# A degree-normalised graph layer on 8 cores: where the direct tiles, the own degrees and the last column sums stand

## What was changed

The turning and weighing of all four direct tiles moves from between tiles 4 and 12 on TensorE to directly behind the column sums, and waits there for the own degrees' inverse, since `turned_block` lies where the turned degrees stood. ScalarE copies the results at tiles 1 to 5 instead of 10 to 18. The own degrees are taken at tile 2 instead of 4, their roots and scaling at tile 3 instead of 5 and 6, the spread of their inverse roots stands behind tile 0 and waits for the last weighed copy; the first z is taken at tile 17 instead of 16. The addition of epsilon is done per pair of tiles instead of per tile. Of the last tile, VectorE sums part 0 alone (2048 columns), ScalarE part 1 alone (1280 columns), and both share part 2, so one addition of sums is left out.

```diff
--- before.py
+++ after.py
@@ -40,18 +40,17 @@
 ACT_COLS = 2176
 LAST_PARTS = [(0, 2048), (2048, 3328), (3328, 4096)]
 DIRECT_ACT_COLS = 1536
-LAST_ACT = [768, 512, 256]
-DEG_ROW_AT = 2
-OWN_DEGREES_AT = 4
-OWN_ROOT_AT = 5
-SCALE_OWN_AT = 6
-DINV_ROW_AT = 9
-SPREAD_AFTER = 3
-OWN_ADDS_AFTER = (4, 6, 16, 18)
-TURN_AFTER = 4
-TAKE_FIRST_AT = 16
-WEIGH_FIRST_AFTER = 15
-SCALE_COLUMNS_AT = 17
+LAST_ACT = [0, 1280, 256]
+DEG_ROW_AT = 1
+OWN_DEGREES_AT = 2
+OWN_ROOT_AT = 3
+SCALE_OWN_AT = 3
+SPREAD_AFTER = 0
+OWN_ADDS_AFTER = (2, 4, 16, 18)
+DINV_ROW_AT = 6
+TAKE_FIRST_AT = 17
+WEIGH_FIRST_AFTER = 16
+SCALE_COLUMNS_AT = 18
 POOL_BLOCKS = 2
 EPS = 1e-5
 SLOPE = 0.01
@@ -110,8 +109,8 @@
         stats = sb("stats", [P, TILES, 6])
         meanvar = sb("meanvar", [P, TILES, 2])
         spread = sb("spread", [P, OTHERS])
-        sum_act = sb("sum_act", [P, OTHERS + 2])
-        sum_dve = sb("sum_dve", [P, OTHERS + 2])
+        sum_act = sb("sum_act", [P, OTHERS + 1])
+        sum_dve = sb("sum_dve", [P, OTHERS + 1])
         degree = sb("degree", [P, OTHERS])
         product = sb("product", [P, OTHERS])
         inverse = sb("inverse", [P, OTHERS])
@@ -280,7 +279,7 @@
             def sum_last(n):
                 act.wait_ge(got_last[n], 16)
                 a = LAST_PARTS[n][0]
-                sum_columns(LAST, a, a + LAST_ACT[n], LAST + n)
+                sum_columns(LAST, a, a + LAST_ACT[n], LAST + n - 1)
 
             def take_roots(count, t0, t1):
                 act.wait_ge(inverse_ready, count)
@@ -329,10 +328,10 @@
                 if t == DINV_ROW_AT:
                     act.wait_ge(dinv_row_made, 1)
                     nc.scalar.copy(dinv_row[:], list_ps[:]).then_inc(dinv_row_ready, 1)
-                n, odd = divmod(t - TURN_AFTER - 6, 2)
-                if not odd and 0 <= n - 1 < len(DIRECT):
+                n = t - DEG_ROW_AT
+                if 1 <= n <= len(DIRECT):
                     copy_weighed(n - 1)
-                if not odd and 0 <= n < len(DIRECT):
+                if 0 <= n < len(DIRECT):
                     copy_turned(n)
 
             sum_tile(DIRECT[0])
@@ -340,7 +339,6 @@
             sum_tile(DIRECT[1])
             direct_roots(1)
             sum_tile(DIRECT[2])
-            sum_last(0)
             direct_roots(2)
             sum_last(1)
             sum_last(2)
@@ -392,8 +390,7 @@
                 sum_columns(t, ACT_COLS, N, t)
                 dve.wait_ge(dve_step, read)
                 step(nc.vector.bn_aggr(meanvar[:, t, :], stats[:, t, :]))
-                mark(rectify(t))
-                add_eps(t).then_inc(dve_taken, 1)
+                rectify(t).then_inc(dve_taken, 1)
 
             def invert_degrees(s):
                 step(nc.vector.scalar_tensor_tensor(out=product[:, s], in0=degree[:, s], scalar=FLOOR,
@@ -404,6 +401,7 @@
 
             def take_degrees(t0, t1):
                 s = slice(t0, t1)
+                mark(nc.vector.tensor_scalar(spread[:, s], meanvar[:, s, 1], EPS, None, ALU.add))
                 dve.wait_ge(act_summed, t1)
                 dve.wait_ge(dve_step, steps[0])
                 step(nc.vector.scalar_tensor_tensor(out=degree[:, s], in0=sum_dve[:, s], scalar=1.0,
@@ -470,18 +468,17 @@
                 nc.vector.tensor_scalar(direct[:, n, :], direct[:, n, :], square[:, one], root[:, one], ALU.mult,
                                         ALU.mult).then_inc(direct_ready, 1)
 
-            def sum_last(n):
+            def sum_last(n, at):
                 dve.wait_ge(got_last[n], 16)
                 a, b = LAST_PARTS[n]
-                sum_columns(LAST, a + LAST_ACT[n], b, LAST + n)
-
-            def add_last_sums(n):
-                s = slice(LAST, LAST + 1)
-                dve.wait_ge(act_summed, LAST + n + 1)
+                sum_columns(LAST, a + LAST_ACT[n], b, at)
+
+            def add_last_sums():
+                s, more = slice(LAST, LAST + 1), slice(LAST + 1, LAST + 2)
+                dve.wait_ge(act_summed, LAST + 2)
                 dve.wait_ge(dve_step, steps[0])
-                step(nc.vector.scalar_tensor_tensor(out=degree[:, s], in0=sum_dve[:, LAST + n:LAST + n + 1],
-                                                    scalar=degree[:, s], in1=sum_act[:, LAST + n:LAST + n + 1],
-                                                    op0=ALU.add, op1=ALU.add))
+                step(nc.vector.scalar_tensor_tensor(out=degree[:, s], in0=sum_dve[:, more], scalar=degree[:, s],
+                                                    in1=sum_act[:, more], op0=ALU.add, op1=ALU.add))
 
             def add_self_loops():
                 dve.wait_ge(own_columns_in, 16)
@@ -583,13 +580,11 @@
             sum_direct(DIRECT[2])
             add_direct_sums(DIRECT[2])
             invert_direct(DIRECT[2])
-            sum_last(0)
+            sum_last(0, LAST)
             scale_direct(2)
             add_direct_sums(LAST)
-            sum_last(1)
-            add_last_sums(1)
-            sum_last(2)
-            add_last_sums(2)
+            sum_last(2, LAST + 1)
+            add_last_sums()
             invert_direct(LAST)
             scale_direct(3)
 
@@ -631,6 +626,7 @@
 
             def spread_dinv():
                 pe.wait_ge(dinv_diag_ready, OWN_TILES)
+                pe.wait_ge(weighed_copied, len(DIRECT))
                 pe.matmul(list_ps[:], ones[:], dinv_diag[:].rearrange("p o n -> p (o n)"), start=True,
                           stop=True).then_inc(dinv_row_made, 1)
 
@@ -695,6 +691,10 @@
                     column_sums(OTHERS, TILES, False, False)
             ins.then_inc(colsum_made, 1)
             turn_own_degrees()
+            pe.wait_ge(own_inverse_ready, 1)
+            for n in range(len(DIRECT)):
+                turn_direct(n)
+                weigh_direct(n)
 
             for t in range(DIRECT[0]):
                 add_tile(t)
@@ -702,11 +702,6 @@
                     spread_dinv()
                 if t in OWN_ADDS_AFTER:
                     add_own(OWN_ADDS_AFTER.index(t))
-                n, odd = divmod(t - TURN_AFTER, 2)
-                if not odd and 0 <= n - 1 < len(DIRECT):
-                    weigh_direct(n - 1)
-                if not odd and 0 <= n < len(DIRECT):
-                    turn_direct(n)
                 if t == WEIGH_FIRST_AFTER:
                     weigh_first()
             add_direct(0)
```

## The program it belongs to

```python
def reference(x, adj, weightr, weightd, bias):
    h = jnp.maximum(_layernorm(x, axis=-1), 0.0)          # x: 4096 x 256, eps 1e-5
    A = adj + jnp.eye(4096)                               # adj: 4096 x 4096 of 0 and 1, sparse
    deg = A.sum(axis=1)
    dinv = jnp.where(deg > 0, jax.lax.rsqrt(deg), 0.0)
    A = A * dinv[:, None] * dinv[None, :]
    h = jnp.concatenate([h[:2048] @ weightr, h[2048:] @ weightd], axis=0)
    return x + jax.nn.leaky_relu(A @ h + bias, negative_slope=0.01)
```

## Baseline

| | before |
|---|---|
| time, median of 3 runs | 158.58 us (158.21 to 158.92) |
| the profiled execution's own time | 158.8 us |
| its span, slowest core (core 2) | 157.0 us |
| spans of cores 0 to 7 | 154.0, 153.5, 157.0, 152.5, 152.6, 153.8, 155.2, 152.3 us |
| busy PE / DVE / ACT / POOL | 112.3 / 115.1 / 85.9 / 49.7 us |
| chain that ended last | DMA 57%, DVE 17%, ACT 8%, PE 7%, issue 6% |
| DMA moved on core 2 | 45.74 MB, mean 291 GB/s |

### Its profile

One profiled execution on the slowest core, in us unless ns is written; L12 is line 12 of the kernel. 1 busy time (PEld: TensorE's weight loads), 2 busy tenths in 40 slices (PEclk: granted clock), 3 DMA queues, 4 the chain that ended last, 5 costly groups with the idle time before them and its releaser, 6 DMA issues.

```text
span 157.0 us, 1269 instructions; the slowest of 8 cores (152.3 to 157.0 us)
## 1 busy us (share of the span) xinstructions
PE 112.3 (72%) x290; PEld 48.9 (31%) x290; DVE 115.1 (73%) x359; ACT 85.9 (55%) x120; POOL 49.7 (32%) x45
## 2 busy tenths in 40 slices
PE   0002999999913075599999559679999994999650
PEld 0000112111103031234455126154554441478330
DVE  0799888990998583999998147606898867678864
ACT  8994000000867492968996166860496686627330
POOL 8992000770214222207753220120242580000021
PEclk9999999999996559879999987969999999599996
DMA  3999999999999999985999999999999999951003
GB/s 132 242 321 324 319 349 347 330 364 327 330 355 337 351 319 337 324 319 191 295 324 297 319 351 337 350 346 337 337 342 323 339 334 336 355 210 72 0 0 134
DMA packets 6281, 45.74 MB, mean 291 GB/s; under 512 B 2252, under 2 KB 2509, under 8 KB 3207
## 3 DMA queue, kind: packets, MB, share of 16 engines
q0 software_dynamic: 4256, 35.18, 65.4%
q1 hardware_dynamic: 2018, 10.49, 20.8%
HBM read 71.83 MB, written 0.52 MB: 461 GB/s over the span
## 4 chain that ended last, share of the span: by engine, by line
DMA 57%; DVE 17%; ACT 8%; PE 7%; issue 6%; SPq 2%; POOL 1%; POOLq 0%; DVEq 0%
DMA slots<-table,fetch 43%; DMA adjT<-columns 14%; ACT slots L274 5%; PE z_ps L618 5%; DVE slots L377 4%; ACT g L295 1%; SPq L209 1%; DVE own_rows L599 1%; DVE z_sb L536 1%; PE list_ps L675 1%; POOL slots L247 1%; DVE stats L391 1%; DVE g L383 1%; DVE own_rows L603 1%; DVE own_rows L524 1%
## 5 line engine op out<-in xcount | busy, mean ns | idle before, releaser
L274 ACT ACTIVATE slots<-slots 128x2176 f32<-128x2176 f32 (+4 forms) x30 | 54.6, 1820 | 42.5 <-DMA slots<-table,fetch 41.4
L618 PE MATMUL z_ps<-adjT,g 128*128 128x512 f32 x96 | 51.0, 678 | 16.2 <-ACT g L295 16.1
L247 POOL DMA_INDIRECT slots<-table,fetch x24 | 27.9, 1163 | 71.7 <-ACT slots L274 35.0
L609 PE MATMUL deg_ps<-adjT,ones 128*1 128x512 f32 x64 | 29.1, 617 | 14.7 <-DMA adjT<-columns 14.7
L377 DVE SCALAR_TENSOR_TENSOR slots<-slots 128x960 f32<-128x960 f32 (+4 forms) x30 | 33.6, 1121 | 0.4 <-DMA slots<-direct_rows,fetch 0.3
L618 PEld LDWEIGHTS z_ps<-adjT,g 128*128 128x128 f32 x96 | 19.9, 216 | 41.7 <-ACT g L295 20.9
L391 DVE BATCH_NORM_STATS2 stats<-slots 128x6 f32<-128x256 f32 x24 | 10.1, 422 | 15.2 <-DMA slots<-table,fetch 14.9
L609 PEld LDWEIGHTS deg_ps<-adjT,ones 128*1 128x1 f32 x64 | 5.5, 86 | 37.5 <-issue 37.5
L368 DVE TENSOR_REDUCE most<-adjT 128x4 f32<-128x2048 f32 x7 | 16.0, 2280 | 0.9 <-DMA adjT<-columns 0.8
L295 ACT ACTIVATE g<-g,c 128x256 f32<-128x256 f32 x24 | 10.8, 498 | 5.1 <-DVE c L419 5.1
L287 ACT ACTIVATE root<-inverse 128x2 f32<-128x2 f32 (+1 forms) x16 | 3.1, 196 | 16.4 <-DVE inverse L402 9.4
(11 more groups left out here) (81 smaller groups left out, 111.4 us busy)
## 6 DMA issues: line engine op xcount, KB each, us to landing
adjT<-columns SPq DMA_DIRECT2D x7, 1024.0 KB, 19.8
adjT<-own_columns SPq DMA_DIRECT2D x1, 1024.0 KB, 9.5
xs<-x_own SPq DMA_DIRECT2D x1, 512.0 KB, 4.2
direct<-x_direct SPq DMA_DIRECT2D x1, 512.0 KB, 6.6
w_sb<-weights SPq DMA_DIRECT2D x1, 512.0 KB
slots<-table,fetch POOLq DMA_INDIRECT x24, 18.3
out<-own_rows SPq DMA_DIRECT2D x1, 256.0 KB, 2.0
out<-own_rows SPq DMA_DIRECT2D x2, 128.0 KB, 1.9
```

Of the source, the lines that this page charges most:

```text
L247: nc.gpsimd.indirect_dma_start(out=slots[:, t % RING, :], out_offset=None, in_=table[:, :], in_offset=at, bounds_check=DIRECT[0] * P - 1, ...
L274: nc.scalar.activation(cols, cols, ACT.Copy, accum_out=sum_act[:, at:at + 1]).then_inc(act_summed, 1)
L609: ins = pe.matmul(colsum_ps, ones[:, 0:1], adjT[:, t, :], start=(first and t == t0), stop=(last and t == t1 - 1))
L618: ins = pe.matmul(z_ps[:, half, k, :], g[:, t % BUFS, k * P:(k + 1) * P], adjT[:, t, :], start=first, stop=last)
```

## Timing with the edit

The kernel now needs 1.7% more time.

The kernel after takes 161.33 us (159.92 to 162.89, 10 runs) against 158.47 us before (157.26 to 160.26, 10 runs). The ratio is 1.0167, 95% interval 1.0117 to 1.0216: slower by about 2.6 us. The ratio and its interval leave out executions in a slower state of the chip, so 2.6 us is not the difference of the two medians, 2.9 us. The profiled execution took 160.8 us with a span of 159.0 us on its slowest core, now core 5. The page after, in part: span, busy time and the chain that ended last.

The account below looks back on a forecast made before the run. Transfers were taken to limit the first 140 us and VectorE the tail. From 158.6 us, 1.3 us for the hole at 70 to 74 us and 0.5 us for the tail were subtracted: 156.8 us, range 154.6 to 159.4.

Parts of the forecast that it names:

- the wait and its order of events: ScalarE's first copy waits for the inverse near 48.7 us; tile 2 starts near 50, pair 0's roots near 55.2 instead of 50.8.
- the strongest way to a slower kernel: At 52 to 68 us: ScalarE's early stall drains the ring by 4 us, less 2 us won at tile 7; about 160.1 us.
- the late release of tiles 4 and 5: Early ring slots: tile 4 released about 4.5 us late, tile 5 about 4 us, thinning the backlog at 60 to 68 us.
- not the whole hole as won but 1.3 us: DMA at 70 to 74 us: of 1.6 us transfer missed, 1.3 us counted as won by moving the own scaling to tile 3.
- The hole to be closed: DMA shares 0.52 and 0.66 at 70 to 74 us, since own scaling at tile 6 releases tile 7's slot late.
- the tail: Last tile, VectorE the limit: three partial sums and two additions become two sums and one addition; 0.5 us won with waits saved.
- the wait before the first z: VectorE's wait of 6.24 us should vanish; nothing booked, since transfers stayed full beneath it.

## Afterwards

### Why the prediction was wrong

It forecast 156.8 us, faster by 1.8 us; the kernel became slower by 2.6 us (ratio 1.0167, 1.0117 to 1.0216). In what follows, transfer missed is the time of a stretch times one less the mean busy share of its sixteen DMA engines.

**The main cause of the measured outcome is one wait that the change puts on ScalarE behind tile 1.** ScalarE must copy the first turned direct tile there, before it may sum tile 2; TensorE may turn it only when VectorE has inverted the own degrees, which stands behind VectorE's tile 2. On core 5, the slowest after, ScalarE stood still for 6.48 us, tile 2 was summed at 52.73 us though it had landed by 47.9 us, and the gather that reuses its slot (the ninth) left at 55.72 instead of 50.02 us. VectorE, waiting for the first roots, passed the delay on to tiles 4 and 5. The ring had too little in hand for that: the DMA share of core 5 fell to 0.78, 0.83 and 0.56 from 55 to 70 us, where before it was 1.02, 0.94 and 0.96. With the same early work but ScalarE's copies moved two tiles later, so that ScalarE does not wait for the turning, the share was back at 1.00, 0.92 and 0.99, and the kernel took 1.0011 (0.9963 to 1.0058) of the time before. With the turning kept early and the own scaling put back, it took 1.0174 (1.0072 to 1.0275). With only the turning put back it took 1.0046 (1.0006 to 1.0086); where that last half per cent comes from is open.

**Right: what bounds the kernel, the wait and its order of events.** The prediction said that transfers are the limit, that ScalarE would start tile 2 near 50 us instead of 45.3, get to its roots near 55.2, and hold tiles 4 and 5 by some 4 us, and it named the drained ring as the strongest way to a slower kernel, at about 160.1 us. On core 2 ScalarE started tile 2 at 49.39 us and its roots at 54.85 us, and the gathers into the slots of tiles 4 and 5 left 5.1 and 4.6 us late. That way to a slower kernel was the outcome, and it was undersized by 1.2 us.

**Wrong: how much the late slots cost.** This is the step that failed. The sum set the late release of tiles 4 and 5 at nothing beyond a smaller gain, "not the whole hole as won but 1.3 us", and it counted no late slots but these two. The runs show a loss: the transfer missed from 50 to 80 us rose from a mean of 2.4 to 5.0 us per core, and the time by 2.6 us. Not two but four gathers in a row left late, since the slots of tiles 2 and 3 were held as well: the ninth to the twelfth left at 52.38, 55.83, 61.40 and 64.22 us on core 2 instead of 48.55, 51.77, 56.35 and 59.59 (3.8 to 5.1 us late), and on core 5 they were 5.4 to 8.4 us late. That the length of this row matters is seen with ScalarE's copies two tiles later: on core 5 the ninth and tenth gathers were then 0.3 us late, the eleventh and twelfth still 3.3 and 2.9 us, and the loss was gone. So slots 4 and 5 alone, some 3 us late, cost nothing that shows there. The stall had been written down with its durations; what was missing was that it holds the slots of tiles 2 and 3 first, and a price for all four. A single late gather in the trace of before gives no fixed price: on core 2 one that left after 4.76 us of idle time on GpSimd was followed by shares of 0.52 and 0.66, while on core 5 the same gather after 4.79 us was followed by 0.92 (70 to 75 us).

**Wrong: one core was taken for all.** The hole to be closed was read on core 2, the slowest one. It missed 3.0 us of transfer from 50 to 80 us (cores 6 and 7 more, 6.3 and 4.4 us), but cores 0, 1, 3, 4 and 5 missed only 0.6 to 1.6 us: there was next to nothing to win on them, and all of them had the new wait to lose by. They became 2.4 to 4.1 us longer, and two of them (0 and 5, mean span 158.6 us each) became the slowest, while core 2 went from 157.2 to 156.1 us. The new wait was also longer on others: 6.48 us on core 5 against 4.32 us on core 2, as tile 2 landed later there and VectorE, whose inverse the chain waits for, was later with it.

**Wrong: the hole on the slowest core was booked as time won.** With the turning put back and the own scaling left early, core 2 missed 0.4 us instead of 3.0, and had moved 1.2 MB more by 130 us; still the tile that begins the tail landed at 128.50 instead of 129.03 us, and core 2's mean span was 157.8 us (before 157.2). When that tile landed, 1.0 MB more had been moved than before, and all of it belonged to tiles behind it, whose transfers are not on the chain that ended last, before or then. So the transfer won went to tiles that did not set the time. Why the tile itself came no earlier was not measured. The share is a mean over sixteen engines, and both summing engines wait for the whole of a tile, so one possibility is that the hole did not lie on the engine that finishes last. The Trainium skill, Perfetto Trace Analysis, section What "DMA-bound" means, lists as one case that a kernel is bound on specific DMA engines; no run here shows it engine by engine.

**Right in size, effect not settled: the tail.** It forecast 0.5 us from one large sum in place of two and one addition less. VectorE's stretch from the first sum of the last tile to its last scaling was 4.85 us on core 2 before and 4.32 us on core 5 after. With only the small steps and the last tile's sums changed, the stretch on core 2 was 4.32 us too, and the kernel took 1.0001 (0.9957 to 1.0045) of the time before, so whether the 0.5 us reach the end is not settled. In the kernel after, core 2 did not have them: ScalarE waited 1.11 us for the second part of the last tile to land, and the same stretch took 4.97 us.

**Right: the wait before the first z.** It forecast that the 6.24 us would vanish and be worth nothing in themselves. They vanished on core 2, and the DMA share beneath them had been full before (1.00 from 100 to 115 us).

**TensorE's clock added to the wait but did not cause it.** On core 5 after, the granted clock was 1.00 (2.4 GHz) from 46 to 48 us, 0.54 from 48 to 50 us and 0.50 (1.2 GHz) from 50 to 55 us; TensorE stood idle for 4.12 us up to its first turning at 51.20 us. That turning took 1.22 us against 0.61 us at 2.4 GHz at 60.4 us, so 0.6 us of the wait of 6.48 us were the clock's. The four passes of the first weighing, behind the wait, took 2.05 us and at 62.8 us 1.10 us. The Trainium skill, TensorE: Matmul & The Clock Gate, section HAM oscillation, says that matmuls which follow a long enough wait start at the slow clock; by that rule the turning right behind the wait is slow, and the trace agrees. With ScalarE's copies two tiles later the clock was 0.50 in the same 5 us, the first turning took the same 1.22 us, and the loss was gone.

### What to carry to other kernels

When a small step moves forward on an in-order engine, follow what it waits for through the other engines and compare that moment with when the engine stood ready: ScalarE's copy that waited 4 to 6 us ahead of its share of a ring's work cost 1.7% of the kernel, and with the same copies two tiles later no cost showed (ratio 1.0011, 0.9963 to 1.0058). Look at every core before pricing a hole that shows on the slowest, since the gain is bounded by what that core has, the loss falls on all, and another core can become the slowest. When a stall stands in a ring's path, list every slot that it holds, the first ones too: here four gathers in a row, 4 to 8 us late, cost 2.6 us, while two of them some 3 us late cost nothing that shows.

### What was not expected of the hardware

Closing the hole in core 2's mean DMA share (the kernel after with the turning put back) moved 1.2 MB more by 130 us and brought the landing of the tile that starts the tail forward by only 0.53 us. Its gather was issued 7.25 us earlier and took longer to land: it left at 104.28 us and had landed by 128.50 us (24.2 us), against 111.53 and 129.03 us (17.5 us) before. The median from issue to landing on core 2 rose likewise for the three gathers of the direct tiles behind it (24.4 us against 18.2) and the three parts of the last tile (23.0 against 18.5), while that of all 24 gathers into the ring changed little (19.4 against 18.3).
